# Row phases of six and eight token rows behind the attention, and a TensorE loop over 24 turns

**Trace summary.** One profiled execution on the slowest core, in us unless ns is written; L12 is line 12 of the kernel. 1 busy time (PEld: TensorE's weight loads), 2 busy tenths in 40 slices (PEclk: granted clock), 3 DMA queues, 4 the chain that ended last, 5 costly groups with the idle time before them and its releaser, 6 DMA issues. The chain is left out here.

```text
span 4163.7 us, 216337 instructions
## 1 busy us (share of the span) xinstructions
PE 4093.7 (98%) x85892; PEld 3300.2 (79%) x85892; DVE 3406.9 (82%) x8870; ACT 3297.8 (79%) x6268; POOL 2123.4 (51%) x2446
## 2 busy tenths in 40 slices
PE   5999999999999999999999999999999999999998
PEld 3788888888888888888888888888888888888876
DVE  6888888888888888888888888888888888888884
ACT  3787888788788878888887888788788878888885
POOL 1455455555555555554555455455555555554554
PEclk8999999999999999999999999999999999999999
DMA  2233223322332332233233223322322332233231
GB/s 65 59 61 74 59 58 69 68 58 60 74 61 58 65 72 58 59 72 64 58 62 74 59 58 69 67 58 60 74 60 58 65 71 58 59 72 63 58 64 38
DMA packets 315779, 262.63 MB, mean 63 GB/s; under 512 B 183531, under 2 KB 315499, under 8 KB 315724
## 3 DMA queue, kind: packets, MB, share of 16 engines
q1 hardware_dynamic: 312824, 260.22, 31.0%
q10 hardware_dynamic: 2900, 1.61, 0.2%
HBM read 41.12 MB, written 19.27 MB: 15 GB/s over the span
## 5 line engine op out<-in xcount | busy, mean ns | idle before, releaser
L686 ACT ACTIVATE hT<-mm,drop 128x392 f32<-128x392 f32 x1536 | 853.6, 587 | 431.6 <-PE mm L367 409.4
L486 PE MATMUL mm<-w2s,hT 128*64 128x96 f32 x24576 | 1084.2, 246 | 0.9 <-ACT hT L686 0.9
L486 PEld LDWEIGHTS mm<-w2s,hT 128*64 128x64 f32 x24576 | 1050.0, 137 | 20.5 <-ACT hT L686 1.6
L1033 POOL TENSOR_TENSOR yb<-yb,b2s 128x384 f32<-128x384 f32 x512 | 547.6, 1070 | 500.6 <-ACT yb L607 500.6
L795 DVE SCALAR_TENSOR_TENSOR prob<-ps_s,score_scale,bias 128x588 f32<-128x588 f32 x512 | 421.8, 824 | 247.8 <-PE ps_s L424 220.6
L1007 POOL TENSOR_TENSOR ve<-mv,eps 128x4 f32<-128x4 f32 x256 | 51.6, 202 | 1102.6 <-DVE mv L773 1102.6
L1041 POOL TENSOR_TENSOR yb<-yb,gate 128x384 f32<-128x384 f32 x512 | 421.7, 834 | 356.8 <-DVE gate L905 356.8
L367 PE MATMUL mm<-tT_high,w_high 97*128 97x392 f16 (+1 forms) x1792 | 517.5, 337 | 5.7 <-ACT hT L686 2.8
L367 PE MATMUL mm<-tT_high,w_low 97*128 97x392 f16 (+1 forms) x1792 | 506.6, 329 | 0.0
L367 PE MATMUL mm<-tT_low,w_high 97*128 97x392 f16 (+1 forms) x1792 | 506.3, 329 | 0.0
L816 DVE TENSOR_TENSOR prob<-prob,rowinv 128x588 f32<-128x588 f32 x512 | 483.9, 945 | 17.7
(11 more groups left out here) (125 smaller groups left out, 7969.2 us busy)
## 6 DMA issues: line engine op xcount, KB each, us to landing
vd<-v SPq DMA_DIRECT2D x512, 384.0 KB, 5.6
x_in<-in_x SPq DMA_DIRECT2D x384, 42.0 KB
xr<-in_x SPq DMA_DIRECT2D x384, 42.0 KB
out<-acc SPq DMA_DIRECT2D x384, 42.0 KB
x_in<-in_x SPq DMA_DIRECT2D x128, 21.0 KB
xr<-in_x SPq DMA_DIRECT2D x128, 21.0 KB
out<-acc SPq DMA_DIRECT2D x128, 21.0 KB
w1s<-in_w ACTq DMA_DIRECT2D x1, 576.0 KB
```

The lines of the kernel that those rows point to most:

```text
L486: ins = nc.tensor.matmul(ps[lanes, t * C:(t + 1) * C], hT[:, e * EC + j, tokens], w2s[:, e * EC + j, :], start=(j == 0), stop=(j == EC - 1))
L686: nc.scalar.activation(hT[:, n, 0:T], mm[bank(f"up{n}")][:, 0:T], ACT.Gelu, scale=drop[:, 1:2]).then_inc(gelu_done, 1)
L1033: nc.gpsimd.tensor_tensor(yb[e][:, :, :], yb[e][:, :, :], b2s[:, e:e + 1, :].broadcast_to([LANES, TILES, C]), ALU.add).then_inc(biased_don ...
```

**Old kernel.**

| | before |
|---|---|
| median of three runs | 4164.49 us |
| the profiled execution's own time | 4165.57 us |
| its span | 4163.7 us |
| TensorE matmul (PE) busy | 4093.7 us, 98% |
| VectorE (DVE) busy | 3406.9 us, 82% |
| ScalarE (ACT) busy | 3297.8 us, 79% |
| GpSimd (POOL) busy | 2123.4 us, 51% |
| mean granted TensorE clock | 0.993 |
| DMA, mean rate over the span | 63 GB/s |

**Task.**

```python
def reference(x, w_qkv, pos_emb, w_out, b_out, gate_w, gate_b, w1, b1, w2, b2):
    # shifted-window attention on a layer norm over the channels, and a residual
    a = roll(_ln_c(x), (-3, -3))                     # WS = 7, DISP = 3
    q, k, v = split(a @ w_qkv.T, 3)                  # 12 heads of 32
    dots = einsum('bhwid,bhwjd->bhwij', win(q), win(k)) * scale + pos_emb[rel]
    dots = dots + mask                               # last row and last column of windows
    o = einsum('bhwij,bhwjd->bhwid', softmax(dots), win(v))
    x = x + roll(merge(o) @ w_out.T + b_out, (3, 3))
    # mixture of 4 experts, the best 2 of each token, and a residual
    t = _to_tokens(x)
    n = _ln_t(t)
    probs = softmax(n @ gate_w + gate_b)
    masked = keep_top_2(probs) / (sum + 1e-9)
    h = gelu(einsum('bsd,edh->ebsh', n, w1) + b1)    # 96 -> 384 for each expert
    y = einsum('ebsh,ehd->ebsd', h, w2) + b2
    return t + einsum('bse,ebsd->bsd', masked, y)
```

**Modification.** Behind the attention, strips are taken in pairs of 14 rows and cut into a phase of 6 rows (even strips, 3 tiles) and one of 8 rows (odd strips, 4 tiles, all full). The eighth row is the seventh of the even strip: its attention output stays in a longer `oT`, and the odd phase reads from there on. All operations behind the attention take 3 or 4 tiles by the parity of the strip. Matmuls of the experts' first product have 336 or 448 columns where all had 392. Loads and stores go in 2 pieces for an even strip and 4 for an odd one, where each took 4. Every engine's loop body is now 2 turns, TensorE's is 24 turns; the order of the parts within a turn is as before.

```diff
+LOOP = 2
+PE_SPAN = 24
+PHASE = TP * (TILES - 1)
+def tiles(odd):
+    return TILES - 1 + odd % 2
...
-        oT = sb("oT", [128, CHUNKS, TOKENS])
+        oT = sb("oT", [128, CHUNKS, 2 * T + SLOT - SIDE])
...
-        def turns(eng, turn):
-            for d in range(-DEPTH, 1):
-                turn(d)
-            with eng.Fori(1, STRIPS - DEPTH) as d:
-                turn(d)
+        def turns(eng, turn, span=2):
+            for d in range(-DEPTH, LOOP):
+                turn(d, d % 2)
+            with eng.Fori(LOOP, STRIPS - DEPTH, span) as d:
+                for n in range(span):
+                    turn(d + n if n else d, LOOP + n)
             for d in range(STRIPS - DEPTH, STRIPS):
-                turn(d)
+                turn(d, d % 2)
...
-            def out_project(i):
+            def out_project(i, odd):
                 pe.wait_ge(oT_done, (i + 1) * PAIRS)
                 ps = take(i, "out")
-                for t in range(TILES):
+                for t in range(tiles(odd)):
                     for c in range(CHUNKS):
-                        for lanes, tokens in halves(t):
+                        for lanes, tokens in halves(t, PHASE * (odd % 2)):
...
-                product(ps[:, 0:T], lambda h: w1_hl[h][:, n * 128:(n + 1) * 128],
-                        lambda h: tT[h][:, 0:T], parts).then_inc(up_filled, 1)
+                product(ps[:, 0:tiles(odd) * TP], lambda h: w1_hl[h][:, n * 128:(n + 1) * 128],
+                        lambda h: tT[h][:, 0:tiles(odd) * TP], parts).then_inc(up_filled, 1)
...
-            def ffn_down(s, e):
+            def ffn_down(s, odd, e):
...
-                for t in range(TILES):
+                for t in range(tiles(odd)):
                     for j in range(EC):
                         for lanes, tokens in halves(t):
...
-            turns(pe, turn)
+            turns(pe, turn, PE_SPAN)
...
-                nc.scalar.activation(hT[:, n, 0:T], mm[bank(f"up{n}")][:, 0:T], ACT.Gelu,
+                nc.scalar.activation(hT[:, n, 0:tiles(odd) * TP], mm[bank(f"up{n}")][:, 0:tiles(odd) * TP], ACT.Gelu,
...
-            def outputs_copy(i, p):
-                if p == 0 and not first(i):
-                    dve.wait_ge(out_filled, i)
+            def outputs_copy(i, odd, p):
+                if p == 0 and not (isinstance(i, int) and i < 2):
+                    dve.wait_ge(out_filled, i - odd % 2)
...
-                dst = oT[:, :, 0:T].rearrange("p c (r e) -> p c r e", e=SIDE)
+                dst = oT[:, :, T * (odd % 2):T * (odd % 2) + T].rearrange("p c (r e) -> p c r e", e=SIDE)
```

More of the change, by code:

```diff
@@ L246, in metaformer_block, with phase_tiles, moved, moved_before @@
                    "down": (yb_done, E), "turn": (probT_done, 2 * PAIRS), "att": (oT_done, PAIRS)}
-        def turns(eng, turn):
-            for d in range(-DEPTH, 1):
-                turn(d)
-            with eng.Fori(1, STRIPS - DEPTH) as d:
-                turn(d)
+        def turns(eng, turn, span=2):
[4 more added lines that the diff above has]
+                    turn(d + n if n else d, LOOP + n)
             for d in range(STRIPS - DEPTH, STRIPS):
-                turn(d)
+                turn(d, d % 2)
         def first(s):
             return isinstance(s, int) and s == 0
+        def phase_tiles(s, odd):
+            if isinstance(s, int):
+                return s // 2 * 7 + 3 + 4 * (odd % 2)
+            return (s >> 1) * 7 + 3 + 4 * (odd % 2)
+        def moved(s, odd):
+            return (s * 3 + 2 + odd % 2) * 16
+        def moved_before(s, odd):
+            return (s * 3 - odd % 2) * 16
         @block.sync
         def _(sp):
-            def rows(dram, i):
+            def strip_rows(i):
                 low = i * WS + SHIFT
@@ L271, in rows, with cut, strip_pieces, phase_pieces @@
                         skip_runtime_bounds_check_because="it is a row of image i >> 3")
[L272 to L279, removed]
+                return low, high
+            def cut(dram, first_row, count):
+                return dram[bass.ds(first_row, count), :, :].rearrange("r c e -> c r e")
+            def strip_pieces(tile, dram, i, odd):
+                low, high = strip_rows(i)
+                even_rows, odd_rows = tile[0:SIDE, :, :], tile[SLOT:SLOT + SIDE, :, :]
+                if odd % 2 == 0:
+                    a = cut(dram, low, WS)
+                    return (even_rows[:, 0:4, :], a[:, 0:7:2, :]), (odd_rows[:, 0:3, :], a[:, 1:6:2, :])
+                a, b = cut(dram, low, 4), cut(dram, high, 3)
+                return ((even_rows[:, 0:2, :], a[:, 0:4:2, :]), (odd_rows[:, 0:2, :], a[:, 1:4:2, :]),
+                        (even_rows[:, 2:4, :], b[:, 0:3:2, :]), (odd_rows[:, 2, :], b[:, 1, :]))
+            def phase_pieces(tile, dram, i, odd):
+                low, high = strip_rows(i)
+                even_rows, odd_rows = tile[0:SIDE, :, :], tile[SLOT:SLOT + SIDE, :, :]
+                if odd % 2 == 0:
+                    a = cut(dram, low, 6)
+                    return (even_rows[:, 0:3, :], a[:, 0:5:2, :]), (odd_rows[:, 0:3, :], a[:, 1:6:2, :])
+                a, b = cut(dram, low - 1, 5), cut(dram, high, 3)
+                return ((even_rows[:, 0:3, :], a[:, 0:5:2, :]), (odd_rows[:, 0:2, :], a[:, 1:4:2, :]),
+                        (even_rows[:, 3, :], b[:, 1, :]), (odd_rows[:, 2:4, :], b[:, 0:3:2, :]))
             def spread_values():
@@ L301, in _, with load_x @@
                     sp.dma_start(posr[at:at + WS, :].rearrange("p (r c) -> p r c", c=WS), near).then_inc(consts_in, 16)
-            def load_x(s):
-                a, b = rows(x, s)
+            def load_x(s, odd):
                 if first(s):
@@ L308, in load_x, with load_residual @@
                     sp.wait_ge(xhat_done, s)
-                move(pieces(x_in, a, b), x_loaded, True)
-            def load_residual(s):
-                a, b = rows(x, s)
+                move(strip_pieces(x_in, x, s, odd), x_loaded, True)
+            def load_residual(s, odd):
                 if first(s):
@@ L324, in value_blocks, with store, turn @@
                 spread_values()
-            def store(s):
-                a, b = rows(out, s)
+            def store(s, odd):
                 sp.wait_ge(acc_done, (s + 1) * E)
-                move(pieces(acc, a, b), stored, False)
-            def turn(d):
+                move(phase_pieces(acc, out, s, odd), stored, False)
+            def turn(d, odd):
                 if valid(d + 2):
                     value_blocks(d + 2)
-                    load_residual(d + 2)
+                    load_residual(d + 2, odd + 2)
                 if valid(d + 4):
-                    load_x(d + 4)
+                    load_x(d + 4, odd + 4)
                 if valid(d):
-                    store(d)
+                    store(d, odd)
             turns(sp, turn)
-            sp.wait_ge(stored, STRIPS * 4 * 16)
+            sp.wait_ge(stored, STRIPS * 3 * 16)
         @block.tensor
@@ L388, in first_norm, with second_norm @@
                 transpose_tiles(take(s, "T1"), xhat, rolls).then_inc(T1_filled, 1)
-            def second_norm(s):
+            def second_norm(s, odd):
                 pe.wait_ge(that_done, s + 1)
-                transpose_tiles(take(s, "T2"), that, flat).then_inc(T2_filled, 1)
+                ps = take(s, "T2")
+                for t in range(tiles(odd)):
+                    ins = nc.tensor.transpose(ps[0:C, t * TP:t * TP + LANES], that[:, t, :], flat[:, :])
+                ins.then_inc(T2_filled, 1)
             def keys(s, c, parts=1):
@@ L461, in out_project, with gate_scores @@
                 ins.then_inc(out_filled, 1)
-            def gate_scores(s):
+            def gate_scores(s, odd):
                 ps = take(s, "gate")
                 pe.wait_ge(tT_done, s + 1)
-                for t in range(TILES):
+                for t in range(tiles(odd)):
                     for a, b in ((0, 0), (0, 1), (1, 0)):
@@ L649, in probT_copy, with gate_exponentials, down_copy @@
                 copy(heads.rearrange("p h w e -> p (h w) e"), src).then_inc(probT_done, 1)
[L651 removed]
+            def gate_exponentials(s, odd):
                 act.wait_ge(gate_read, s + 1)
[L653 to L655 removed]
+                nc.scalar.activation(gex[:, 0:tiles(odd), :], gex[:, 0:tiles(odd), :], ACT.Exp,
+                                     scale=drop[0:LANES, 2:3]).then_inc(gate_exp, 1)
+            def down_copy(s, odd, e):
                 n = s * E + e
@@ L660, in down_copy, with normalise @@
                 act.wait_ge(down_done, n + 1)
-                copy(yb[e][:, :, :], mm[bank(f"down{e}")][0:LANES, 0:TILES * C].rearrange(
+                copy(yb[e][:, 0:tiles(odd), :], mm[bank(f"down{e}")][0:LANES, 0:tiles(odd) * C].rearrange(
                     "p (t c) -> p t c", c=C)).then_inc(yb_done, 1)
-            def normalise(dst, src, rs, shift, ready, done, s):
+            def normalise(dst, src, rs, shift, ready, done, s, count=TILES):
```

(90 more changed lines are left out.)

198 lines of the change are left out of this document (98 added, 100 removed).

**Forecast.** TensorE was taken to bound the kernel at 31.75 us a turn. Savings of about 165 us gave 4000 us; 13 us of waits and less than 10 us of jumps made about 4018 us, 3985 to 4060 in 8 of 10 cases.

**Effect.** Slower: a run takes 1.4% more time than it did.

The changed kernel took 4219.56 us (median of 4 runs, 4217.37 to 4234.62) against 4165.74 us before, 1.0137 times the time, 95% interval 1.0112 to 1.0162. It is slower by 54 us, where 4018 us had been forecast.

What follows compares the result with a forecast made beforehand.

Steps and rivals of the forecast that it cites:

- TensorE bounds the loop: TensorE, busy for all of 128 us at full clock, sets the loop's 31.75 us a turn; work leaving its queue leaves the time.
- The saving of 1.24 us a turn: Output projection and experts' second product lose an eighth of their records, 24 + 6 = 30 a turn: 159 us over 128 turns.
- the term for waits: In even turns of about 28.5 us, VectorE and ScalarE come close, so waits may leak back: 0.1 us a turn, 13 us.
- The four jumps back: Jumps back over TensorE's long loop body may each cost a pause of 1 to 3 us, less than 10 us in all.
- The strongest way to slower: Instruction fetch for TensorE's 24-turn body falls behind by 2 us a turn: 256 us come back, about 4260 us.
- slower by any way: The whole changed kernel takes longer than the kernel before: chance 0.05.
- The unrolled turns at 3997 to 4029 us: Unrolled turns of the kernel before, 0.3 us longer than looped ones, speak against dear fetch; that on all turns: about 4055 us.

**Why the prediction was wrong.**

The forecast was 4018 us, 3985 to 4060, faster. The changed kernel took 4219.56 us for 4165.74, 1.4% slower. Main cause: the transfer of the attention's value blocks, which had landed just 0.42 us before its use in each turn of the loop, became what TensorE waits for. In an even turn (every other pass, in which most of the experts' work has three tiles) TensorE had 0.8 us less work to hide it, its issue came 0.5 us later behind a store, and its flight was 1.1 us longer. The fetch of instructions that a loop body of 24 turns brings gives 0.8 us of these 1.1 when it alone is put into the kernel before; the other 0.3 us was not isolated. TensorE waited for the transfer 95 us in all, ran at half clock for 126 us (63 us lost) where it had never done so in the loop before, and waited 38 us for instructions. With the transfer taken off the path (two buffers, issued ahead of the store) and all else of the change kept, the kernel took 4008.47 us. The long body and the shorter work both load the same transfer: against a kernel before of 4165.96 us, half of the fourth tile's columns left out gained 67 us, the long body alone lost 138 us, and both together lost 89 us. The change without its long body was not run, so how the loss divides in the changed kernel itself is not shown.

Point by point:

- TensorE bounds the loop, and what leaves its queue leaves the time, as long as the others keep up. The first half held: 100% busy at full clock before. The other engines kept up too: with the transfer off the path TensorE was busy for all of 128 us, with VectorE at 107. The transfer did not.
- The saving of 1.24 us a turn and about 0.05 for the gate, from 41 ns a record: right. With the transfer off the path two turns took 60.85 us for 63.51, which is 1.33 us a turn.
- **The step that failed**: the term for waits, "waits through the four-bank ring may leak back; I take 0.1 us a turn, 13 us" (the ring is the four PSUM banks that TensorE's products use in turn), and with it the fetch, for which the sum had nothing but the jumps back. The turn took 1.83 us more than its work, by waits and slow clock, and not through the ring: in 108 turns TensorE waited for the transfer and for instructions, and no wait for a bank's reader shows. I compared the busy time of the compute engines only. A transfer issued once per turn has no busy time in that table: its start was tied to the end of one product and its landing to the start of another, and TensorE's program between them was 11.58 us, beside a chain of 1.12 us to the issue, 10.03 to the landing and 0.14 to the start of the product, 11.29 in all. The change takes 0.8 us from that program in even turns and 0.2 in odd ones, so even with the transfer as fast as before an even turn would wait some 0.5 us (an estimate, 11.29 less 10.8). In the kernel before with 0.8 us less work a turn and no fetch (4099.14 us), the product started 0.14 us behind the landing in all 108 turns, and only 0.52 of 0.8 us came through.
- The four jumps back, 1 to 3 us each and less than 10 us in all: they were 2.7, 3.1, 3.0 and 3.1 us, 12 us in all. A size, and slightly low. The Trainium skill, "Runtime: NRT & Kernel Launch", Instruction fetch mechanics, says that a taken branch whose target is not in the current window of two pages forces a fetch before execution goes on. The four pauses agree with it. The kernel before does not: its body of one turn, 671 matmuls and 671 weight loads, is longer than two blocks of 256 instructions, and its jumps back moved no instruction packet in the loop.
- The strongest way to slower, that the fetch falls behind TensorE by 2 us a turn, for 4260 us; slower by any way was given a chance of 0.05. The fetch did cost: put into the kernel before by itself it made 4303.43 us for 4165.96, 1.21 us a turn. But it did not fall behind as a stream. Its packets of 16384 bytes, 5.6 a turn, each of about 1 us, lengthened the flight of the value blocks from 10.03 to 10.85 us, and TensorE waited for instructions while such a transfer was in flight (beside the jumps, all 26 waits over 0.3 us there, and all 23 in the changed kernel; with a second buffer and the old order 24 of 32, the other 8 just after a flight). With the transfer moved, the changed kernel's 10.96 MB cost 10.9 us of waits at the four jumps and 17 us at half clock behind them. The same section of the Trainium skill says that TensorE's instruction memory is refilled in blocks of 16 KiB by its own DMA queue and holds 2048 instructions. The packet size agrees with the trace, and so does it that a body of one turn (1342 matmul and weight-load records) moved nothing in the loop and one of 24 turns was fetched anew.
- The unrolled turns at 3997 to 4029 us, only 0.3 us longer than looped ones, were taken to speak against a dear fetch: two turns were too few. Over 108 turns of the kernel before with the long body it was 1.21 us a turn.

**What to carry to other kernels.**

Before TensorE's program is made shorter, look for every transfer whose issue hangs on one of its instructions and whose landing another needs, and set the work between the two beside the time from issue to landing: a slack of 0.4 us shows in no table of waits. Give such a transfer a second buffer and issue it ahead of any store that waits in the same queue; here both together were worth 211 us, the buffer alone nothing, and the new place alone lost 626 us. A loop body that must be fetched again cost little where no transfer had to land in time (11 us of waits at four jumps, and 17 us at half clock), and 138 us where one with 0.4 us of slack did.

**What the runs showed of the hardware that was not expected.**

- Instruction packets of 16384 bytes and a transfer of 4 x 384 KB slow each other. In the kernel before with the loop body of 24 turns a packet that starts in a flight took 1.26 us (median), outside of one 0.96, and the transfer took 10.85 us for 10.03.
- Half clock followed the longer waits. In the changed kernel TensorE was granted it for 126 us in 108 turns, in 30 stretches, 26 of them at a wait for the value blocks of 1.3 to 2.6 us. The kernel before with the long body had 44 such waits of 0.2 to 1.5 us (31.7 us in all) and 51 us at half clock, in five stretches: four at the jumps and one at a wait of 1.5 us for instructions.
- Halving the columns of float32 matmuls with 64 weight columns from 96 to 48 did not halve their time: the block of 48 records, 12 of them halved, went from 1.98 us to 1.82. At 41 ns a record the 12 had taken 0.50 us, which leaves them about 0.33 (an estimate).
